# Key norms folded into the key sums, weights scaled on tokens, and a re-planned order, in an 8-core attention and expert block

**Trace summary.** The page is one execution under the profiler, slowest core; times in us unless marked ns, Lnnn a source line. Parts: engine busy times, 40 slices in busy tenths (PEclk is TensorE's granted clock), DMA queues, the critical chain, the costliest instruction groups (busy, mean ns, idle before and its releaser), DMA issues.

```text
span 82.0 us, 1930 instructions; the slowest of 8 cores (79.7 to 82.0 us)
## 1 busy us (share of the span) xinstructions
PE 73.6 (90%) x671; PEld 57.7 (70%) x671; DVE 53.9 (66%) x247; ACT 41.7 (51%) x105; POOL 34.7 (42%) x68
## 2 busy tenths in 40 slices
PE   3998199998999999999998999999998999999940
PEld 1327165554678987889987777777777889999930
DVE  0002000326998996699999999959458599899660
ACT  2300000114697548446876697999964594712200
POOL 7970000000002477301786929984024970706820
PEclk9999858999999999999999999999999999999998
DMA  0799999999643100000100000010000000000001
GB/s 21 90 324 280 314 295 270 210 190 216 139 116 138 42 12 0 0 0 0 31 13 0 4 4 0 12 24 0 12 0 0 0 0 0 8 0 0 0 0 36
DMA packets 2231, 5.75 MB, mean 70 GB/s; under 512 B 1117, under 2 KB 1470, under 8 KB 1838
## 3 DMA queue, kind: packets, MB, share of 16 engines
q1 hardware_dynamic: 2222, 5.63, 27.2%
HBM read 5.41 MB, written 0.07 MB: 67 GB/s over the span
## 4 chain that ended last, share of the span: by engine, by line
PE 36%; DVE 28%; DMA 10%; ACT 8%; POOL 7%; issue 6%; SPq 1%; POOLq 1%; DVEq 0%
DMA X<-in_x 10%; PE bank L885 9%; PE bank L1055 4%; PE bank L1019 4%; POOL R L431 4%; PE bank L1038 3%; ACT PR L536 3%; DVE BN L619 3%; PE bank L853 3%; DVE XN L635 2%; POOL RL L421 2%; DVE MV L622 2%; PE bank L922 2%; DVE HH L793 2%; PE bank L933 2%
## 5 line engine op out<-in xcount | busy, mean ns | idle before, releaser
L885 PE MATMUL bank<-X,G 128*64 128x256 f32 x64 | 9.2, 439 | 2.0 <-DMA X<-in_x 2.0
L371 POOL TENSOR_TENSOR K2R<-QK,st 128x192 f32<-128x192 f32 x3 | 1.5, 506 | 21.5 <-DVE st L644 21.4
L359 POOL TENSOR_TENSOR WL<-WR,WH 128x341 fp32r<-128x341 f32 x8 | 7.1, 911 | 5.0 <-ACT WH L455 5.0
L885 PEld LDWEIGHTS bank<-X,G 128*64 128x64 f32 x64 | 5.1, 158 | 4.7 <-issue 3.3
L557 ACT ACTIVATE SI<-bank,bias 114x288 f32<-114x288 f32 (+1 forms) x12 | 5.5, 503 | 5.4 <-PE bank L1085 5.3
L1085 PE MATMUL bank<-FT,WH 128*114 128x288 f32 (+5 forms) x30 | 8.1, 301 | 0.2 <-ACT SI L557 0.2
L536 ACT ACTIVATE PR<-bank,bias 128x384 f32<-128x384 f32 (+2 forms) x18 | 7.8, 540 | 0.7 <-PE bank L1038 0.6
L853 PE MATMUL bank<-zeros 128*128 128x128 bf16 x91 | 8.2, 221 | 0.0
L1128 PE MATMUL bank<-W,HH 114*96 114x64 f32 (+2 forms) x78 | 7.8, 253 | 0.0
L1085 PE MATMUL bank<-FT,WL 128*114 128x288 f32 (+5 forms) x30 | 7.6, 282 | 0.0
L1128 PEld LDWEIGHTS bank<-W,HH 114*96 114x96 f32 (+1 forms) x78 | 7.5, 164 | 0.0
(11 more groups left out here) (177 smaller groups left out, 183.9 us busy)
## 6 DMA issues: line engine op xcount, KB each, us to landing
X<-in_x SPq DMA_DIRECT2D x2, 1088.0 KB, 10.0
WR<-in_w_exp SPq DMA_DIRECT2D x2, 682.2 KB, 16.7
W<-in_w SPq DMA_DIRECT2D x1, 684.0 KB
cst<-in_consts SPq DMA_DIRECT2D x1, 388.0 KB, 13.2
Wt<-in_w_tok SPq DMA_DIRECT2D x1, 315.0 KB
small<-in_w_late SPq DMA_DIRECT2D x1, 121.2 KB, 11.0
small<-in_w_early SPq DMA_DIRECT2D x1, 81.5 KB
HO<-H SPq DMA_DIRECT2D x3, 24.0 KB, 1.9
```

The costliest lines, as they stand in the source:

```text
L359: po.tensor_tensor(part(WL), part(WR), part(WH), ALU.subtract).then_inc(z["w_split"], 1)
L885: ins = pe.matmul(dst[C * h:C * h + C, 0:half * NPATCH], G[:, i, :], X[:, b, q, half * h:half * h + half, j:j + NPATCH], start=(i == 0), s ...
```

**Starting point.**

| | before |
|---|---|
| median of 3 runs | 84.09 us (83.43 to 97.29) |
| profiled execution, its own time | 83.81 us |
| its span, slowest core | 82.0 us (cores 79.7 to 82.0) |
| busy: TensorE | 73.6 us, 90% of the span |
| busy: VectorE | 53.9 us, 66% |
| busy: ScalarE | 41.7 us, 51% |
| busy: GpSimd | 34.7 us, 42% |
| chain that ended last, by engine | TensorE 36%, VectorE 28%, DMA 10%, ScalarE 8%, GpSimd 7%, issue 6% |

**Computes.**

```python
# block 1: linear attention over N = 1152 tokens, C = 64
q, k, v = split(layernorm(h) @ W_qkv + b_qkv);  q, k centred over C
k2 = k*k / (sum(k*k, -1) + 1e-7);  k2 = k2 / max(norm(k2, axis=tokens), 1e-12)
q2 = q*q / (sum(q*q, -1) + 1e-7);  q2 = q2 / max(norm(q2, axis=C), 1e-12)
h = h + (v + q2 @ (k2.T @ v) / sqrt(N)) @ W_out + b_out
# block 2: rmsnorm, causal attention with rotary tables, then 8 experts, top 2
flat = x * rsqrt(mean(x*x) + 1e-6) * ln2_w
w = top-2 weights of softmax(flat @ router_w.T)
out = sum_e w[:, e] * ((silu(flat @ w1[e].T) * (flat @ w3[e].T)) @ w2[e].T)
h = h + x + out
```

**Modification.**

- `a_kv`: one product a tile (64 + 3 columns of weights, 128 columns moving) in place of two; the squares of the reciprocals stand in two more columns of XN, the fourth powers and the scaled squares side by side in QK4. The key norm comes out of `kv_out` by one more product with a column of the identity, and `k_max` follows it.
- The scaling of the expert weights (`scale`) is gone; tokens are multiplied by the norm weights in `w_x2` instead.
- `b_hi`: the rounding of H is a ScalarE copy, before it was a second VectorE add in `b_h1`.
- Experts: the last two pairs are added onto R by VectorE straight from PSUM; GpSimd adds the first two pairs into R2, and `join` adds R2 to R.
- The silu table is loaded by an instruction of its own (`silu_set`).
- ORDER is another sequence throughout, with 70 dummies of 128 columns.

```diff
 ORDER (the head and the tail of it)
-    prep_ln1.0 prep_qk.0 keep.0.3 prep_id.0 keep.1.2 tap.0 a_stats.0 a_norm.0 keep.2.1 tap2.0 keep.3.1 a_kr.0 tap.1 tok_turn.0 ...
-    w_exp.1 w_exp.2 add.0 weight.3 add.1 add.2 silu.10 silu.11 weight2.0 combine.9 combine.10 combine.11
+    keep.0.8 keep.1.8 tap.0 prep_qk.0 a_stats.0 keep.2.1 tap2.0 keep.3.1 a_kr.0 a_kr.1 a_kr.2 tok_copy.0 tap.1 tok_turn.0 ...
+    weight.2 combine.7 combine.8 hidden.11 weight2.2 gate.11 join.0 weight.3 combine.9 combine.10 combine.11 silu.11 add.0 weight2.3 add.1
...
-        QK4 = sb("QK4", [P, TILES, 2, C])
-        K2R = sb("K2R", [P, TILES, C])
+        QK4 = sb("QK4", [P, TILES, 3, C])
...
-                pe.matmul(acc[0:C + 1, 0:C], XN[:, t, :], K2R[:, t, :], ...)
-                rr = st[:, n, 45 + 2 * r + 1:45 + 2 * r + 2]
-                ins = pe.matmul(acc[0:C, C:C + 1], QK4[:, t, 1, :], rr, start=False, ...)
+                ins = pe.matmul(acc[0:C + 3, 0:2 * C], XN[:, t, :], QK4[:, t, 1:3, :].rearrange("p a c -> p (a c)"), ...)
...
             def kv_sum(_):
                 ve.wait_ge(z["a_kv"], NG)
-                ve.tensor_scalar(kst[:, 0:1], acc[0:C, C:C + 1], 1e-24, None, ALU.max).then_inc(z["p_c"], 1)
-                ve.tensor_copy(KXT[:, :], acc[0:C + 1, 0:C]).then_inc(z["p_kvT"], 1)
+                ve.tensor_copy(KXT[:, :], bank[banks["kv"]][0:C + 3, 0:2 * C]).then_inc(z["p_kvT"], 1)
+            def k_max(_):
+                ve.wait_ge(z["p_n"], 1)
+                ve.tensor_scalar(kst[:, 0:1], bank[banks["kv_out", 0][0]][0:C, C:C + 1], 1e-24, None, ALU.max).then_inc(z["p_c"], 1)
...
             def kv_out(_):
-                pe.matmul(take(...)[0:C, 0:C], KXT[:, :], WVO[:, :], start=True, stop=True).then_inc(z["p_kvo"], 1)
+                pe.matmul(dst[0:C, 0:C], KXT[0:C + 1, C:2 * C], WVO[:, :], start=True, stop=True)
+                pe.matmul(dst[0:C, C:C + 1], KXT[:, 0:C], ident[0:C + 3, C + 2:C + 3], start=True, stop=True).then_inc(z["p_n"], 1)
...
-            def scale(i):
-                part = WR[:, WCOLS // SPLITS * i:WCOLS // SPLITS * (i + 1)]
-                ve.tensor_scalar(part, part, WR[:, WCOLS:WCOLS + 1], None, ALU.mult).then_inc(z["w_ln2"], 1)
...
-                ve.tensor_tensor(HNL[:, tiles(n), 0, :], h, mixed, ALU.add)
                 ve.tensor_tensor(h, h, mixed, ALU.add).then_inc(z["b_h1"], 1)
...
+            def b_hi(n):
+                ac.wait_ge(z["b_h1"], n + 1)
+                ac.activation(HNL[:, tiles(n), 0, :], H[:, tiles(n), :], ACT.Copy).then_inc(z["b_hi"], 1)
...
+                ve.tensor_tensor(XL[:, n, :], x2, ln2_row, ALU.mult).then_inc(z["w_xl"], 1)
...
+            def silu_set(_):
+                ac.preload_act_table(ACT.Silu)
...
-                if v < PAIRS - 1:
+                if v < DIRECT:
                     ve.tensor_tensor(YW[:, v], y, bc(WA[:, :, 2 * v:2 * v + 2], [OG, NG, 2, C]), ALU.mult).then_inc(z["m_yw"], 1)
                     return
...
+                onto(v, 0).then_inc(z["m_p"], 1)
+            def weight2(v):
+                ve.wait_ge(z["m_y"], 3 * v + 3)
+                ve.wait_ge(z["m_p"], v - DIRECT + 1)
+                onto(v, 1).then_inc(z["m_end" if v == PAIRS - 1 else "m_yw"], 1)
+            def join(_):
+                ve.wait_ge(z["m_tr"], 2 * DIRECT - 1)
+                ve.wait_ge(z["m_yw"], PAIRS - 1)
+                ve.tensor_tensor(R[:, :, :], R[:, :, :], R2[:, :, :], ALU.add).then_inc(z["m_j"], 1)
+            def onto(v, e):
+                y = bank[banks["last", 0] if v == PAIRS - 1 and e else banks["pair", v]]...
+                for n in range(NG):
+                    ins = ve.scalar_tensor_tensor(out=R[:, n, :], in0=y[:, n, e, :], scalar=WA[...], in1=R[:, n, :], op0=ALU.mult, op1=ALU.add)
```

More of the change, by code:

```diff
@@ L51 @@
 PAIRS = NE // 2
+DIRECT = PAIRS - 2
 CUT = (0, 114, 226, 340)
@@ L84 @@
 K_CEN = K_MASK + 2 * P
-K_COLS = K_CEN + P
+K_LN2 = K_CEN + P
+K_COLS = K_LN2 + C
 def chunk(c):
@@ L105 @@
 ORDER = """
[L106 to L125, removed]
@@ L126 @@
-    silu.9 gate.6 hidden.10 combine.5 combine.6 r_init.1 weight.0 combine.7 gate.7 combine.8 gate.8 weight.1 gate.9 gate.10 weight.2 gate.11 hidden.11 r_init.2
-    w_exp.1 w_exp.2 add.0 weight.3 add.1 add.2 silu.10 silu.11 weight2.0 combine.9 combine.10 combine.11
+    keep.0.8 keep.1.8 tap.0 prep_qk.0 a_stats.0 keep.2.1 tap2.0 keep.3.1 a_kr.0 a_kr.1 a_kr.2 tok_copy.0 tap.1 tok_turn.0 tok_place.0 tap2.1 a_rstd.0 tok_copy.1
+    wvo.0 prep_ln1.0 tok_turn.1 keep.4.7 tok_place.1 a_turn.0 cen.0 prep_id.0 prep_mask.0 a_qk.0 a_norm.0 keep.5.1 keep.6.5 a_xT.0 a_turn.1 a_turn.2 a_rstd.1
@@ new lines @@
+    a_rstd.2 a_square.0 a_qk.1 a_qk.2 a_stats.1 a_stats.2 bb.0 a_norm.1 a_xT.1 a_kv.0 a_kv.1 a_fourth.0 a_kv.2 a_norm.2 a_xT.2 a_r.0 a_square.1 a_square.2
+    a_q2.0 a_q2.1 a_q2.2 wvo_copy.0 a_n2.0 a_fourth.1 a_r.1 a_r.2 a_n2.1 a_n2.2 a_bias.0 a_fourth.2 a_turnq.0 a_bias.1 a_rq.0 a_rq.1 kv_sum.0 keep.7.1 a_rq.2
+    a_end.0 kv_out.0 keep.8.1 k_max.0 bb_copy.0 a_turnq.1 a_turnq.2 b_mix.0 kv_rsqrt.0 b_mix.1 b_mix.2 kv_end.0 a_bias.2 prep_ffn.0 high.0 keep.9.8 a_end.1
+    a_end.2 b_turn.0 b_rq.0 high.1 b_hi.0 b_rr.0 b_hi.1 b_h1.0 b_hi.2 b_stats.0 low.0 b_turn.1 b_turn.2 b_h1.1 b_hl.0 b_tab.0 b_tab.1 b_h1.2 b_hl.1 b_projk.0
@@ new lines @@
+    b_hT.0 b_hT.1 b_hl.2 b_rqc.0 b_ropeq.0 b_projq.0 b_projq.1 keep.10.5 b_stats.1 b_projk.1 b_hqT.0 b_hqT.1 keep.11.3 b_rq.1 b_rq.2 b_rr.1 b_qs.0 b_stats.2
+    b_hT.2 b_tab.2 b_rr.2 b_ropek.0 b_projk.2 high.2 high.3 b_ropeq.1 high.4 b_ropeq.2 b_hqT.2 b_turnk.0 b_turnq.0 b_rqc.1 b_rqc.2 b_qs.1 b_putk.0 b_va.0
+    b_putq.0 b_projq.2 keep.12.4 b_turnk.1 max.0.0 max.1.0 b_ropek.1 b_ropek.2 own_rs.0 b_putk.1 row_max.0.0 row_max.1.0 max.2.0 low.1 low.2 b_qs.2 row_max.2.0
+    b_turnq.1 b_putq.1 b_turnk.2 max.3.0 max.4.0 max.4.1 row_split.0 row_turn.0 b_putk.2 max.5.0 b_va.1 row_put.0 row_max.3.0 row_max.4.0 row_max.4.1 b_turnq.2
@@ new lines @@
+    b_putq.2 max.5.1 score.0.0 score.0.1 row_max.5.0 exp.0.0 exp.0.1 row_max.5.1 score.0.2 max.6.0 max.6.1 own_d.0 exp.0.2 row_split.1 b_va.2 weigh.0.0 low.3
+    weigh.0.1 weigh.0.2 row_turn.1 row_put.1 y_copy.0 max.7.0 max.7.1 max.8.0 row_max.6.0 low.4 low.5 score.1.0 score.1.1 row_max.6.1 row_max.7.0 exp.1.0
+    row_max.7.1 score.1.2 score.1.3 exp.1.1 exp.1.2 score.1.4 max.8.1 max.8.2 score.1.5 r_init.0 low.6 low.7 exp.1.3 exp.1.4 weigh.1.0 weigh.1.1 w_exp.0
+    weigh.1.2 weigh.1.3 weigh.1.4 weigh.1.5 row_turn.2 w_out.0 keep.13.1 row_max.8.0 score.2.0 row_max.8.1 exp.1.5 high.5 row_max.8.2 high.6 score.2.1 y_copy.1
@@ new lines @@
+    row_split.2 row_put.2 exp.2.0 score.2.2 w_x2.0 score.2.3 score.2.4 exp.2.1 score.2.5 exp.2.2 score.2.6 score.2.7 score.2.8 w_out.1 weigh.2.0 weigh.2.1
+    w_x2.1 weigh.2.2 weigh.2.3 weigh.2.4 weigh.2.5 weigh.2.6 weigh.2.7 weigh.2.8 keep.14.2 r_init.1 r_init.2 exp.2.3 exp.2.4 w_out.2 w_norm.0 w_norm.1 keep.15.7
+    exp.2.5 exp.2.6 exp.2.7 exp.2.8 w_ft.0 w_ft.1 w_rs.0 w_route.0 w_rs.1 y_copy.2 high.7 w_fT.0 w_fT.1 early.0 w_rs.2 w_x2.2 w_top.0 early.1 w_route.1 early.2
+    keep.16.7 w_ft.2 w_norm.2 w_top.1 hidden.0 silu_set.0 w_fT.2 silu.0 silu.1 hidden.1 hidden.2 hidden.3 hidden.4 w_best.0 silu.2 w_exp.1 gate.0 silu.3 silu.4
@@ L128 @@
+    gate.1 w_route.2 gate.2 gate.3 hidden.5 w_top.2 hidden.6 hidden.7 gate.4 gate.5 gate.6 combine.0 combine.1 hidden.8 silu.5 silu.6 silu.7 silu.8 silu.9
+    silu.10 combine.2 combine.3 combine.4 hidden.9 w_exp.2 combine.5 combine.6 gate.7 w_best.1 w_best.2 hidden.10 gate.8 weight.0 gate.9 gate.10 weight.1
+    weight.2 combine.7 combine.8 hidden.11 weight2.2 gate.11 join.0 weight.3 combine.9 combine.10 combine.11 silu.11 add.0 weight2.3 add.1
 """
@@ L155, in plan @@
         if kind == "combine" and n % 3 == 0:
-            banks["pair", n // 3] = hold(item, ("weight", n // 3))
-            if n // 3 == PAIRS - 1:
-                banks["last", 0] = hold(item, ("weight2", 0))
+            v = n // 3
+            banks["pair", v] = hold(item, ("weight2" if v == DIRECT else "weight", v))
+            if v == PAIRS - 1:
+                banks["last", 0] = hold(item, ("weight2", v))
         for i in user:
@@ L187, in build @@
         masks = cst[:, K_MASK:K_CEN]
-        centre = cst[0:C, K_CEN:K_COLS]
-        WR = sb("WR", [P, WCOLS + 1])
+        centre = cst[0:C, K_CEN:K_LN2]
+        ln2_row = cst[0:OG, K_LN2:K_COLS]
+        WR = sb("WR", [P, WCOLS])
         WH = sb("WH", [P, WCOLS], F32R)
@@ L211, in build @@
         st = sb("st", [P, NG, 64])
-        XN = sb("XN", [P, TILES, C + 1])
+        XN = sb("XN", [P, TILES, C + 3])
         XT = sb("XT", [P, NG, GW])
         QK2 = sb("QK2", [P, TILES, 2, C + 1])
-        QK4 = sb("QK4", [P, TILES, 2, C])
-        K2R = sb("K2R", [P, TILES, C])
+        QK4 = sb("QK4", [P, TILES, 3, C])
         Q2 = sb("Q2", [P, TILES, C])
-        KXT = sb("KXT", [C + 1, C])
+        KXT = sb("KXT", [C + 3, 2 * C])
         kst = sb("kst", [C, 4])
@@ L250, in build @@
         SQ = sb("SQ", [OG, NG, C])
```

(91 more changed lines are left out.)

3 lines of the change are left out of this document (removed).

**Forecast.** The kernel was taken as a long chain through small steps on all engines, TensorE only looking full through dummies. Gains 0.5 + 1.2 + 0.3 + 0.3 + 0.2 = 2.5 us took 84.1 to 81.6 us, range 79.6 to 84.0.

**Effect.** New time over old: 1.012, so slower.

| | before | after |
|---|---|---|
| median | 84.11 us (5 runs, 83.43 to 97.29) | 85.09 us (5 runs, 84.76 to 87.06) |
| ratio to before | 1 | 1.012, 95% interval 1.0064 to 1.0175 |
| profiled execution, its own time | 83.81 us | 86.59 us |
| spans of its cores | 79.7 to 82.0 us | 79.9 to 84.8 us |
| mean granted clock of its cores | 0.974 to 1.000 | 0.913 to 0.998 |

The kernel became 1.2% slower where 3% faster was forecast.

What follows compares the result with a forecast made beforehand.

Steps and rivals of the forecast that it cites:

- The head: First patch products: 16 dummies instead of 5 roughly halve TensorE's gap; 1.45 us go if the clock holds, 0.5 us counted.
- The key sums: Up to mixing: one product per key tile, waits 2.6 to 1.5 us; scalings 0.5 us; longer norm costs 0.4; net 1.2.
- Rounding on ScalarE: Rounding of H: takes a VectorE pass away from each group but adds a hop; 0.3 us gained.
- The silu table loaded ahead: Table load placed ahead of the last turned tokens; 0.3 us gained.
- The tail: VectorE's 0.96 us wait for GpSimd's adds goes, the third pair adds VectorE work; VectorE becomes the limit; net gain 0.2 us.
- Slower if the clock drops in a stage where it held, 84.5 us: 21 fewer dummies drop TensorE's clock, stretching products, and the tail's added VectorE work shows; 84.5 us; slower given 0.09.

**Why the prediction was wrong.**

The main cause of the measured outcome is a wait on VectorE that the forecast did not have: in the changed kernel the subtraction that splits the first group's row maxima, three columns of 128 partitions, took 2.0 us instead of 0.17 us, because GpSimd was at work on the low part of the rotated queries (0.32 us) and then on two weight remainders of 341 columns (1.76 us). With GpSimd made to wait for that subtraction ahead of the remainders, by one semaphore wait, the kernel took 80.05 us and was 2.6% faster than the one before (interval 2.0% to 3.2%), where the change itself was 1.2% slower.

The wait cost twice. TensorE turns the row maxima right behind that subtraction, and it stood still for 1.6 us ahead of the first turn of row maxima on all eight cores, and behind that gap the granted clock fell on six of them. Two rows of core 0 by stretches of 2 us (start and end; busy us of TensorE, weight loads, VectorE, ScalarE, GpSimd; granted clock; DMA) show the order of events, gap first and clock after:

```profile
42.00:44.00 2.00, 0.56 (x6) 0.49 (x7) 2.00 (x3) 0.12 (x1) 2.00 (x3) 1.00 0.01 4
...
46.00:48.00 2.00, 2.00 (x18) 1.24 (x17) 1.93 (x7) 0.23 (x1) 1.44 (x2) 0.50 0.17 32
```

When 24 and 10 dummy products filled the two gaps and the wait on VectorE stayed at 2.00 us, the kernel took 82.54 us. The clock thus cost about 2 us (2.5 us by the medians, 1.4 us by the ratios to the kernel before) and the wait itself, with its repeat at the second group's split, 2.4 us, the step from there to the 80.13 us of the kernel with GpSimd held back at both splits.

The Trainium skill, page "SBUF — State Buffer", section "Who interferes with whom", says that a VectorE instruction with two SBUF inputs contends with a GpSimd instruction that reads SBUF. The trace agrees: the subtraction of two SBUF operands waited 2.0 us, while VectorE's three reductions of one operand beside the next two remainders took the same 0.28 us as ever. The summary of that page of the Trainium skill says that the second to issue "fully blocks until the first finishes"; here the measurement goes further, as VectorE waited past the end of the first, at 41.45 us, for the two that followed without a gap, to 43.2 us. Had it got its turn at the first end, the wait would have been 0.3 us; it was 2.0 us.

Point by point:

- "Faster by 2.5 us, to 81.6 us, likely": wrong in the outcome, since the sum priced each stage by itself and never asked what the stages would meet once they moved. The step that failed is the adding up: it took for granted that what a stage gains arrives at the end, and put VectorE's waiting for GpSimd ahead of the scores at nothing. It cost 2.4 us, and about 2 us more by the clock. With the collision removed the sum came out about right: beside its own runs of before the kernel gained 2.6%, some 2.2 us (2.8 us by the medians, 82.81 to 80.05 us). But its terms were not right, as the next points show.
- The head (16 dummies ahead of the first patch products, 0.5 us counted): the clock drop of 1.45 us did not occur on any core of the changed kernel's profile. Before it occurred on two of eight, and those two set the time of that execution: 82.0 us, the next 80.8 us, so 1.2 us where it strikes. The reason given was wrong: the dummies did not halve the gap, which was 0.7 to 2.3 us on the cores before (1.55 us in the mean) and 1.0 to 2.1 us after (1.59 us), and one core before passed a gap of 2.26 us at the upper clock. The drop came on 4 of 32 profiled cores with 5 dummies there and on none of 32 with 16; whether the dummies are what prevents it was not tested.
- The key sums (1.5 us with 0.5 us from the scalings, less 0.4 us): the instruction times were right, 18 of 279 ns. The place where they would pay was not. With the nine products alone the stretch from the token turn to mixing went from 12.80 to 13.14 us, with the scalings alone taken out to 12.75 us, with both to 12.38 us. So neither change, nor the two together, explains more than 0.4 us. The prediction also put six of the eight scalings between key sums and mixing; in the trace before four ran there. What remains of the way to the changed kernel's 10.51 us came with the new order: 44 dummies, 3.5 us of TensorE's busy time, stood in that stretch before, and 8 after. The order was not run alone, so this is what is left over, not a measurement.
- Rounding on ScalarE (0.3 us): from mixing to the turn of row maxima the kernel with GpSimd held back took 11.86 us against 12.31 us. The size was about right, though this stretch has a new order too and the term was not tested alone.
- The silu table loaded ahead (0.3 us): wrong. The load takes 1.28 us either way, and now stands in front of the copy of the last turned tokens, which TensorE waits 0.65 us for. The first gate starts when VectorE is through with the routing weights (at 65.17 us on core 4), by when the first silu is long done, so an earlier silu could not help it.
- The tail (0.2 us): VectorE became the limit, as said. From the second turn of row maxima to the end the change took 30.56 us against 30.85 us, all of the expert stages together.
- "Slower if the clock drops in a stage where it held, 84.5 us": a drop of the clock is half of how the time came to the other side, but the prediction laid it on the missing dummies. These alone were not the cause: with the same 70 dummies and one wait of GpSimd, no core's clock fell ahead of the last 2 us. The slowest core of the changed kernel's profile (84.8 us) did lose 3 us to a drop in the stretch that has 8 dummies instead of 44; this is the prediction's mechanism or something else, and it came on none of the 24 profiled cores of the three variants with the same order.

**What to carry to other kernels.**

Where VectorE and GpSimd both read SBUF, a schedule can hang on which of them starts first, by hundredths of a microsecond: look for tiny VectorE instructions with a mean far above their size, and see what GpSimd does beside them. Bulk GpSimd work that is not urgent should wait by a semaphore for the short VectorE instruction that TensorE needs next, and not merely come behind it as the timing happens to fall. And a gap on TensorE can cost twice, once as time and once as clock.
